# Moving two layer norms of a feed-forward loop from VectorE to ScalarE and GpSimd, and the covariance one iteration on

### What does this kernel compute?

```python
# x: 16 x 256 x 128; sa, ca, ga, sb, cb, gb: rows of 128 for each sequence
h = layernorm(x) * (1 + ca) + sa
# attention with random features, 16 heads of 64
out1 = layernorm(h + attn_out, ln1_g, ln1_b)      # eps 1e-6: "attention's norm"
f = elu(out1 @ W1 + b1) @ W2 + b2                 # 512 hidden
x = x + ga * layernorm(out1 + f, ln2_g, ln2_b)
h = layernorm(x) * (1 + cb) + sb                  # "the last norm", sb is the shift row
q = h @ w_q                                       # batch norm over all 16 x 256 tokens
...                                               # product keys, top 8 experts of 1024 per head
x = x + gb * experts(h)
```

### What does the change do?

Attention's norm, `(x - mean) * rs`, was one VectorE instruction per tile. Now VectorE makes `-mean * rs` for many tiles at once (`shifts`, two calls for all 32 tiles) and ScalarE computes `x * rs + shift`, two sequences ahead instead of three. The last norm's scale and shift, `ct * rs + sb`, was one VectorE instruction per tile behind the centring. Now ScalarE scales, one iteration later than the centring, and GpSimd adds the row `sb` to both tiles with one instruction; the covariance follows an iteration later. GpSimd makes the second deviation at the end of its iteration instead of in its middle.

```diff
-    TURN0, FIRST, HIDDEN, SECOND, GATED, COV = 0, 1, 2, 3, 4, 5
+    TURN0, FIRST, HIDDEN, SECOND, GATED, LAST_NORM, COV = 0, 1, 2, 3, 4, 5, 6
-    AHEAD = 3
+    AHEAD = 2
+    SHIFTS, SHIFT_ITS = (0, TILES - 12, TILES), (None, 5)
...
# vector
-        def second_modulation(b):
-
-            dve.wait_ge(rstd[2], b + 1)
-            dve.wait_ge(centred[2], b + 1)
-            wait_free(dve, cov_ready, b)
-            for j in range(JT):
-                last = nc.vector.scalar_tensor_tensor(h2[:, b % 2, j, 0:D], ct[2][:, j, :], rs[2][:, b % 2, j:j + 1], rows_of(b, R_SB), MUL, ADD)
-            last.then_inc(h2_ready, 1)
-
-        def normalise_x1(b):
-
-            if not inside(b, BATCH):
-                return
-            dve.wait_ge(queries["x1_deviation"], b + 1)
-            for j in range(JT):
-                n = b * JT + j
-                last = nc.vector.tensor_scalar(x1_of(w, n), x1_of(w, n), w["mv1"][:, n, 0:1], w["rs1"][:, n:n + 1], SUB, MUL)
-            last.then_inc(x1_normed, 1)
+        def shifts(k):
+
+            group = slice(SHIFTS[k], SHIFTS[k + 1])
+            dve.wait_ge(queries["x1_deviation"], SHIFTS[k + 1] // JT)
+            nc.vector.scalar_tensor_tensor(nb1[:, group], w["mv1"][:, group, 0], -1.0, w["rs1"][:, group], MUL, MUL).then_inc(x1_shifted, 1)
...
-            if inside(it - COV, BATCH):
-                second_modulation(it - COV)
             if inside(gate, BATCH):
                 add_gated(gate)
-            normalise_x1(it + AHEAD)
+            if it == SHIFT_ITS[1]:
+                shifts(1)
...
-        for b in range(AHEAD):
-            normalise_x1(b)
-        return body, last
+        return body, last, shifts
# gpsimd
...
-            rsigma(2, it - GATED)
+            b = it - LAST_NORM
+            if inside(b, BATCH):
+                pool.wait_ge(scaled, b + 1)
+                wait_rows(pool, b)
+                nc.gpsimd.tensor_tensor(h2[:, b % 2, :, 0:D], h2[:, b % 2, :, 0:D], bc(rows_of(b, R_SB), 1, JT), ADD).then_inc(h2_ready, 1)
             b = it - SECOND
...
+            rsigma(2, it - GATED)
# scalar
+        def normalise_x1(b):
+
+            act.wait_ge(x1_shifted, 1 + (b * JT >= SHIFTS[1]))
+            for j in range(JT):
+                n = b * JT + j
+                last = nc.scalar.activation(x1_of(w, n), x1_of(w, n), ACT.Identity, bias=nb1[:, n:n + 1], scale=w["rs1"][:, n:n + 1])
+            last.then_inc(x1_normed, 1)
+
+        def scale(b):
+
+            act.wait_ge(rstd[2], b + 1)
+            act.wait_ge(centred[2], b + 1)
+            wait_free(act, cov_ready, b)
+            for j in range(JT):
+                last = nc.scalar.activation(h2[:, b % 2, j, 0:D], ct[2][:, j, :], ACT.Identity, scale=rs[2][:, b % 2, j:j + 1])
+            last.then_inc(scaled, 1)
...
         def body(it, par, pair):
             if inside(it - TURN0, BATCH):
                 keep_o1(it - TURN0)
+            if inside(it + AHEAD, BATCH):
+                normalise_x1(it + AHEAD)
+            if inside(it - LAST_NORM, BATCH):
+                scale(it - LAST_NORM)
             if inside(it - FIRST, BATCH):
                 keep_z(it - FIRST)
                 exponential(it - FIRST)
# attention_phase
+        SHIFTED_IN, NORMED_IN = 27, (28, 30)
...
+                if step[0] == SHIFTED_IN:
+                    shifts(0)                              # VectorE, behind queries 27
...
+                if step[0] in NORMED_IN:
+                    normalise_x1(NORMED_IN.index(step[0])) # ScalarE, behind queries 28 and 30
...
-            for step in its(ENDS - TILES, BATCH + 5):
+            for step in its(ENDS - TILES, BATCH + 6):      # on every engine
```

More of the change, by code:

```diff
@@ L1273, in ffn_stage @@
     o1s = [s.sb(f"o1s{i}", [P, 2, SEQ], F32R) for i in range(2)]
+    nb1 = w["nb1"]
     z = s.sb("z", [P, 2, FC, SEQ])
@@ L1288, in ffn_stage @@
     centred = [None] + [t.sem(f"centred{i}") for i in (1, 2)]
-    x1_normed, x1_turned, o1_split, o1_ready = (t.sem(n) for n in ("x1_normed", "x1_turned", "o1_split", "o1_ready"))
+    x1_shifted, x1_normed, x1_turned, o1_split, o1_ready = (t.sem(n) for n in ("x1_shifted", "x1_normed", "x1_turned", "o1_split", "o1_ready"))
     f1_ready, z_ready, e_ready, hid_ready, sum_ready = (t.sem(n) for n in ("f1_ready", "z_ready", "e_ready", "hid_ready", "sum_ready"))
-    x_biased, gated, h2_ready, h2_turned, h2_kept = (t.sem(n) for n in ("x_biased", "gated", "h2_ready", "h2_turned", "h2_kept"))
+    x_biased, gated, scaled, h2_ready, h2_turned, h2_kept = (
+        t.sem(n) for n in ("x_biased", "gated", "scaled", "h2_ready", "h2_turned", "h2_kept"))
     cov_ready, w_turned, w_kept = t.sem("cov_ready"), t.sem("w_turned"), t.sem("w_kept")
@@ L1298, in ffn_stage @@
     sources = (None, lambda b, j: pX[b % 2][:, j, :], lambda b, j: w["x"][:, b * JT + j, :])
-    used = (None, gated, h2_ready)
-    TURN0, FIRST, HIDDEN, SECOND, GATED, COV = 0, 1, 2, 3, 4, 5
+    used = (None, gated, scaled)
+    TURN0, FIRST, HIDDEN, SECOND, GATED, LAST_NORM, COV = 0, 1, 2, 3, 4, 5, 6
     wq, krow, down = w["wq"], w["krow"], w["down"]
@@ L1500, in body @@
                 nc.scalar.activation(w["act_e"][:, k // 2, EH * (k % 2):EH * (k % 2 + 1), :], pG[k % 2], ACT.Gelu_apprx_tanh).then_inc(gelu_ready, 1)
-        return body
+        return body, normalise_x1
     def tensor(pe):
@@ L1655, in _ @@
             keep_totals(0)
+            feed_forward, last, shifts = ffn["vector"](dve)
             for step in its(0, TILES):
                 queries(*step)
-            feed_forward, last = ffn["vector"](dve)
+                if step[0] == SHIFTED_IN:
+                    shifts(0)
             for step, ahead in zip(its(TILES, ENDS), its(0, ENDS)):
@@ L1674, in _ @@
                 feed_forward(*ahead)
-            for step in its(ENDS - TILES, BATCH + 5):
+            for step in its(ENDS - TILES, BATCH + 6):
                 feed_forward(*step)
@@ L1681, in _ @@
             square, scales, queries = qry["scalar"](act)
-            feed_forward = ffn["scalar"](act)
+            feed_forward, normalise_x1 = ffn["scalar"](act)
             exponential(LAST, SLOT, 0)
@@ L2269, in build @@
         for name, shape, dt in (
-            ("ident", [P, P], F32), ("ident16", [P, P], F16), ("ones", [P, P], F32), ("mhalf", [P, QB], F32), ("mv1", [P, TILES, 2], F32), ("rs1", [P, TILES], F32), ("h", [P, TILES, D], F32),
+            ("ident", [P, P], F32), ("ident16", [P, P], F16), ("ones", [P, P], F32), ("mhalf", [P, QB], F32), ("mv1", [P, TILES, 2], F32), ("rs1", [P, TILES], F32), ("nb1", [P, TILES], F32), ("h", [P, TILES, D], F32),
             ("x", [P, TILES, D], F32), ("mod", [P, BATCH, NV], F32),
```

### What does the profiler show before the change?

How to read it: one execution, slowest core, us unless ns; L and a number is a source line. 1 busy time by engine, 2 the same in 40 slices (tenths; PEclk the granted TensorE clock), 3 DMA queues, 4 the chain that set the end, 5 groups by cost and what they waited for, 6 DMA issues and landing times. The chain is left out here.

```text
span 674.8 us, 12466 instructions; the slowest of 8 cores (670.5 to 674.8 us)
## 1 busy us (share of the span) xinstructions
PE 582.7 (86%) x3964; PEld 454.2 (67%) x3964; DVE 534.9 (79%) x1527; ACT 364.2 (54%) x691; POOL 467.8 (69%) x589
## 2 busy tenths in 40 slices
PE   5999999999997999999999999769878877827577
PEld 4765656665654887787877887668767776405567
DVE  3677877777776789888888888967888885589964
ACT  3575576776755556655556556538655531123331
POOL 4357666667555889999999999835676764357770
PEclk9999999999999899999999999989998997555565
DMA  8300000000002110111521110100111110000000
GB/s 229 77 2 1 2 0 2 2 0 1 1 1 67 33 32 37 63 33 33 121 84 51 46 34 33 47 1 1 48 42 39 47 33 1 0 0 2 5 5 9
DMA packets 15041, 21.37 MB, mean 32 GB/s; under 512 B 2384, under 2 KB 9600, under 8 KB 14848
## 3 DMA queue, kind: packets, MB, share of 16 engines
q1 hardware_dynamic: 14976, 20.58, 10.1%
HBM read 20.12 MB, written 0.39 MB: 30 GB/s over the span
## 5 line engine op out<-in xcount | busy, mean ns | idle before, releaser
L1092 POOL TENSOR_TENSOR qry_weigh<-qry_qf,qry_ksb 128x512 f32<-128x512 f32 x64 | 97.0, 1516 | 0.7 <-issue 0.5
L537 POOL TENSOR_TENSOR key_half<-key_sq 128x256 f32<-128x256 f32 x64 | 46.8, 731 | 59.4 <-ACT key_sq L782 59.4
L1141 ACT ACTIVATE qry_qf<-qry_qf 128x512 f32<-128x512 f32 x64 | 40.2, 628 | 86.0 <-DVE qry_qf L1018 86.0
L1253 PEld LDWEIGHTS mid_O<-w_G,qry_qnT 128*128 128x128 f32 x512 | 61.7, 191 | 4.6 <-ACT qry_qnT L1166 2.0
L1096 POOL TENSOR_TENSOR qry_wsum<-qry_weigh 128x256 f32<-128x256 f32 x64 | 59.9, 935 | 6.5 <-DVE qry_den L1025 1.6
L1253 PE MATMUL mid_O<-w_G,qry_qnT 128*128 128x128 f32 x512 | 62.6, 275 | 1.5 <-ACT qry_qnT L1166 1.5
L673 PE MATMUL mid_E<-key_arg,w_h 128*128 128x512 f32 x128 | 60.0, 592 | 0.0
L380 DVE TENSOR_REDUCE key_rmax<-mid_D 128x1 f32<-128x512 f32 x64 | 43.9, 685 | 18.4 <-PE mid_D L91 18.4
L1084 POOL TENSOR_TENSOR qry_shift<-qry_sq 128x256 f32<-128x256 f32 x64 | 46.8, 733 | 13.4 <-ACT qry_sq L1135 13.4
L1030 DVE SCALAR_TENSOR_TENSOR qry_qn<-qry_qf,qry_den 128x1024 f32<-128x1024 f32 x32 | 51.6, 1613 | 1.1
L397 DVE TENSOR_TENSOR key_arg<-mid_D,key_diag 128x512 f32<-128x512 f32 x64 | 44.3, 692 | 2.2
(11 more groups left out here) (306 smaller groups left out, 1731.3 us busy)
## 6 DMA issues: line engine op xcount, KB each, us to landing
qry_ksb<-ks_rows SPq DMA_DIRECT2D x16, 512.0 KB, 3.8
ffn_rows<-mod_rows SPq DMA_DIRECT2D x16, 256.0 KB, 3.1
w_wq<-in_L_ffn_w_q SPq DMA_DIRECT2D x1, 1024.0 KB, 11.5
w_x<-in_L_attn_x SPq DMA_DIRECT2D x1, 768.0 KB, 10.6
w_G<-in_L_attn_Wk SPq DMA_DIRECT2D x1, 512.0 KB, 3.7
w_G<-in_L_attn_Wq SPq DMA_DIRECT2D x1, 512.0 KB, 6.9
w_G<-in_L_attn_Wv SPq DMA_DIRECT2D x1, 512.0 KB, 9.7
w_G<-in_L_attn_Wo SPq DMA_DIRECT2D x1, 512.0 KB, 11.1
```

Of the source, the lines that this page charges most:

```text
L537: nc.gpsimd.tensor_tensor(half[:, u, :, :], heads[:, :, 0:DH // 2], heads[:, :, DH // 2:DH], ADD).then_inc(sq_halved, 1)
L1092: nc.gpsimd.tensor_tensor(weigh[:, cols], qf[:, n % 3, cols], ksb[:, b % 2, cols], MUL).then_inc(weighed, 1)
L1253: last = nc.tensor.matmul(pO[:, 0, 0:D], qnT[:, p, :], kv[:, b, p, :], start=(p == 0), stop=(p == PAIRS - 1))
```

### What were the times without the change?

| what | value |
|---|---|
| time, median of 3 runs | 676.27 us (675.62 to 676.4) |
| profiled execution, its own time | 676.62 us |
| its span, slowest core | 674.8 us (8 cores: 670.5 to 674.8) |
| busy: PE / DVE / ACT / POOL | 582.7 / 534.9 / 364.2 / 467.8 us |
| queries end, feed-forward alone | from about 455 us |
| feed-forward ends (copy of the covariance) | 563 us |
| L1480, ScalarE, 128x256 from PSUM | 64 of mean 480 ns |
| granted clock, 500 to 560 us | 0.95 to 1.00 |
| granted clock, 560 to 600 us | 0.62 |

### Did it help?

The edit saved 1.0% of the run time.

The changed kernel takes 669.36 us (median of 4 runs, 668.61 to 669.62) against 676.34 us before: ratio 0.9897, 95% interval 0.9883 to 0.9911. The profiled execution took 669.62 us, its span on the slowest core is 667.8 us (8 cores: 662.8 to 667.8).

A forecast was written before the change was run, and what follows sets the result against it. The prediction took GpSimd and its collisions with VectorE to bound the loop at 5.8 us. Gains of 7.8 (loop) and 2 (queries' end) less 1.2 (end) made 8.6 us less, 667.7; it predicted 667.5 us, between 662 and 673.

The forecast's parts named there:

- GpSimd and these collisions set the period: Feed-forward loop: GpSimd, at 5.2 us, and its SBUF collisions with VectorE were expected to set a period of 5.8 us.
- The loop's gain: Feed-forward loop: period 5.8 us, 0.65 us less in some 12 iterations, 7.8 us in all.
- the 0.61 ahead of it partly becomes waiting: Loop, ahead of the gated add: as that waits for GpSimd's deviation, the 0.61 us taken off VectorE is not all gained.
- The collisions: Loop: VectorE and GpSimd in SBUF hold each other up, as where the gated pair takes 1.07 instead of 0.61 us.
- ScalarE's two pairs: Loop: two pairs of 128-column activations added to ScalarE, estimated at some 1.3 us, bringing it to about 5.1 us.
- Where the queries end: Six norms in a row holding VectorE for 2.96 us go to ScalarE: 2.5 us less, of which 2 counted.
- they go to ScalarE, which has room: End of the queries: ScalarE can take the six norms off VectorE, 2.5 us less, 2 counted.
- The end: Last norm: ScalarE's pair and GpSimd's 0.73 replace VectorE's 0.61, with two handovers more, costing 1.2 us.
- The other side: Loop: GpSimd waits 1.3 us for ScalarE's scaling, deviations come late; period 6.6 us, time 677 us; slower given 0.06.

### Why was the prediction right in the sum, and wrong in two of its terms?

The forecast was 667.5 us (662 to 673), the measured time 669.36. Direction and size hold. But the loop gave 1.5 us more than forecast, and the place where the queries end cost 1.0 us where 2 less had been counted. These two errors have opposite signs and partly cancel, so that the sum came within 2 us is in part luck.

**"GpSimd and these collisions set the period": wrong for GpSimd, right for the collisions.** The forecast rightly called VectorE nearly full before the change (busy 5.78 of 6.50 us), but handed the limit to GpSimd after it. VectorE keeps it: it has no recorded wait ahead of the gated add in the steady loop. The strongest evidence is a run of the changed kernel with the iotas, 0.59 us of GpSimd's iteration, moved out of the loop: the period stayed at 5.49 and 5.59 us. GpSimd's length doesn't set the period; its collisions with VectorE do count.

**The loop's gain, forecast as a period of 5.8 us and 7.8 us in all: too small.** It was 5.54 us in the steady loop and 9.3 us over 14 periods. (The forecast multiplied 0.65 us by 12 iterations; 6.48 less 5.8 is 0.68.) The failed step is "the 0.61 ahead of it partly becomes waiting". By the two timelines a period fell by 0.94 us: 0.51 for attention's norm (start to start), and 0.99 for the last norm's pair with its 0.38 us of waiting, less 0.55 for collisions that the gated pair got. The waiting vanished because of the third, smallest part of the change, the place of GpSimd's second deviation. Before, its first deviation stood behind an addition and an iota, met VectorE's merge and was held up by it (0.72 us instead of 0.22). At the end of the iteration the second deviation is followed at once by the first, and both are begun ahead of the merge. With this alone put back in the middle the kernel took 682.8 us, 1% more than before the change: VectorE then stood 0.90 us ahead of the gated add, and its merge took 1.64 to 1.72 instead of 1.22.

**This is the main cause of the measured outcome:** VectorE's program in the loop lost 1.12 us for the two pairs (0.61 and 0.51, start to start) and its wait of 0.38 us, and got 0.55 us of collisions, 0.94 us less in a period, since the order of GpSimd's work lets the relief through. Neither half did it alone. With attention's norm alone moved the kernel gained 0.4% (a period of 6.09, the wait of 0.38 still there); with the last norm alone moved it gained 0.2% (a period of 6.35, the wait gone, but attention's norm, left on VectorE, now stood beside GpSimd's addition of the other row and took 1.34 us instead of 0.59). Together they gained 1.0%.

**The collisions: right in kind, too low in size in the gated pair.** It went from 1.07 to 1.46 or 1.56 us. That isn't the price of the new addition, though: without the shift row the period was 5.60 us, because the next addition moved up and collided in its place. ScalarE's two pairs, put at some 1.3 us, took 1.56 (0.69 and 0.87), which the period doesn't show.

The Trainium skill, page "SBUF — State Buffer", section "Who interferes with whom", states that a VectorE instruction with two SBUF inputs contends with a GpSimd instruction that reads SBUF and not with one that only writes it, and that the later one is blocked in full. This case's traces agree: the gated pair grew from 0.61 to 1.07 and 1.56 us beside one and two GpSimd instructions that read SBUF, GpSimd's split behind the merge from 0.72 to 1.29, and the merge beside an iota stayed at 1.22. One case differs, and there the measurement decides: GpSimd's power on two numbers, 0.71 us, reads SBUF too, but the merge begun 0.17 us behind it took 1.22 us in every iteration.

**Where the queries end, forecast 2 us less: wrong, measured 1.0 us more on the slowest core.** The step was "they go to ScalarE, which has room". Three things took it. First, ScalarE had no room just there: a pair of norms (0.87 us) put behind the exponential at 413.11 delayed the query's square from 0.51 us behind the exponential's start to 1.30. GpSimd's sum of it (L1084) then began behind VectorE's normalisation instead of ahead of it and took 1.51 us instead of 0.74, so VectorE idled 0.62 us for it, where it had not idled before; that stretch of two tiles got 0.56 us longer. The rows, before:

```profile
413.38 0.58 ACT L1135 ACTIVATE qry_sq<-mid_K 128x512 f32<-128x512 f32 x1
...
414.05 0.74 POOL L1084 TENSOR_TENSOR qry_shift<-qry_sq 128x256 f32<-128x256 f32 x1
...
415.79 0.41 DVE L1011 TENSOR_REDUCE qry_off<-qry_shift 128x8 f32<-128x264 f32 x1
```

and after:

```profile
412.59 0.62 ACT L1141 ACTIVATE qry_qf<-qry_qf 128x512 f32<-128x512 f32 x1
413.11 0.87 ACT L1462 ACTIVATE w_h<-w_h,w_nb,w_rs 128x128 f32<-128x128 f32 x2
413.89 0.57 ACT L1135 ACTIVATE qry_sq<-mid_K 128x512 f32<-128x512 f32 x1
...
414.54 1.51 POOL L1084 TENSOR_TENSOR qry_shift<-qry_sq 128x256 f32<-128x256 f32 x1 [0.76 <-ACT qry_sq L1135]
...
416.08 0.43 DVE L1011 TENSOR_REDUCE qry_off<-qry_shift 128x8 f32<-128x264 f32 x1 [0.62 <-POOL qry_shift L1084]
```

Second, of the 2.96 us that the norms had taken on VectorE 1.3 came through by the last normalisation, as GpSimd's sums then collided with it (1.59 us for 0.72). In the first iterations of the feed-forward ScalarE's norm stands ahead of its copies of the first product, which delays them by 0.8 us. So even a core without the third disturbance gained only 0.4 us from the fourth last normalisation to the second gated add (48.4 for 48.8). Third, on four cores of eight, the slowest among them, VectorE's last normalisation now began 0.01 us ahead of GpSimd's first split of the feed-forward, which took 1.80 instead of 0.72 us; TensorE waited 4.30 us for it, against 1.66 on the other four, and its granted clock over 440 to 450 us was 0.83, a mean between its levels of 2.4 and 1.2 GHz, against 1.00 on the other four. The four cores took 2.4 us more over the same stretch (50.8 against 48.4). Not all of this is new: the slowest core of the kernel before had the fallen clock without the collision and took 50.4 there, 1.6 above its cores at 48.8, so against it the third disturbance is worth some 0.8 us, as an estimate (2.4 less 1.6). With the 0.56 of the first, and less the 0.4 gained, this makes the 1.0 us. Where VectorE's last normalisation was made to wait for the split, no core had the collision and two had the fallen clock; the time, 667.71 us, isn't told from that of the changed kernel by its interval.

**The end, forecast 1.2 us more: right in the number, partly by luck.** It is 1.25 us. The last norm in two parts, the forecast's only cause, gives 0.79 of it: ScalarE's pair 0.70 and GpSimd's addition 0.64 between the last deviation and the covariance, where VectorE's pair took 0.62. The other 0.46 is the last gated pair, held up by the new addition (1.07 us for 0.62). The run without the addition took 1.17 us less at this place (4.30 for 5.47).

**The other side,** GpSimd standing 1.3 us in each iteration before its addition for ScalarE's scaling, did not come: the addition follows the split without a gap (500.73 plus 1.29, then 501.98), as ScalarE scales at 499.51, right behind the deviation.

### What carries over to other kernels?

Before moving work from VectorE to GpSimd, list for each engine what stands beside what in one period: here a GpSimd addition of 0.7 us cost VectorE 0.4 to 0.5 us where VectorE's instruction reads two SBUF tensors, and 0.75 us beside a `tensor_scalar` pair with one, but nothing beside statistics, and an iota cost nothing beside the merge. Taking one addition away didn't help (5.60 us for 5.54), as the next one moved up. A small result on the slow engine that the full engine waits for (here a deviation of 0.9 us) belongs right behind the statistics that feed it, ahead of long instructions of the other; its place was worth 13 us here, more than the whole change. An engine's mean idle time doesn't say that it has room at the spot where the work is put: look at who waits for the instruction behind it.

### What did the runs show of the hardware that had not been expected?

- Beside a GpSimd addition VectorE's `tensor_scalar` with one SBUF tensor input is held up as well: the pair of norms took 1.34 us instead of 0.59. `bn_stats` on an SBUF tile isn't: its pair took 0.49 us beside the addition at 502.63 and 0.47 without one [that of 499.77 to 500.24 in the kernel before].
- Less than 0.2 us decides which of the two engines waits: begun 0.01 us behind VectorE's normalisation GpSimd's split took 1.80 us, begun 0.16 us ahead of it 0.72. On the same program four cores of eight had the first and lost 2.4 us, with the granted clock that fell on the same four (0.83 for 1.00).
- GpSimd's power on two numbers per partition takes 0.71 us, as long as an addition on 256 (0.72). VectorE's merge, begun 0.17 us behind it, doesn't hold it up, and isn't held up by it: it takes 1.22 us, as beside an iota.
